# Which engine splits layer 0's self weight, and in which node tiles

## The edit

The high halves of parts 0 to 7 are made by ScalarE in node tiles 4 to 7, after groups 1 and 5 of each; the low halves of all eight by VectorE in the same tiles, after the one-hots of groups 3 and 7. GpSimd makes none and only adds counts. Tiles 8 and 9 split nothing.

```diff
@@ low_part
             eng.wait_ge(w_high, n * KT + k + 1)
+            if not isinstance(k, int):
+                apart(eng)
...
@@ gpsimd
-            def low_ws0(k, step):
...
-            adds(2)
-            pool.wait_ge(scale_ready, 3)
-            with pool.Fori(3, 6) as i:
-                adds(i)
-                for m in range(2):
-                    low_ws0(i - 3, m)
-            with pool.Fori(6, NG // LOT) as i:
+            with pool.Fori(2, NG // LOT) as i:
                 adds(i)
...
@@ scalar
-                        if splits == "ws0":
-                            if isinstance(t, int) and t == JT - 1:
-                                if g in (1, 3, 5):
-                                    split(splits, KT - 3 + g // 2)
-                            elif g == 6:
-                                split(splits, t - 4)
-                        elif splits and g in (1, 5):
+                        if splits and g in (1, 5):
                             split(splits, 4 * i - 8 + 2 * r + g // 4)
...
             with act.Fori(2, 4) as i:
                 panels(i, 0, "ws0")
-            panels(4, 0, "ws0")
+            panels(4, 0)
...
@@ vector
             with dve.Fori(2, JT // 2 - 1) as i:
                 for r in range(2):
-                    z_tile(i, r)
+                    z_tile(i, r, lambda g: low_part(dve, "ws0", 4 * i - 8 + 2 * r + g // 4) if g in (3, 7) else None)
...
-            z_tile(JT // 2 - 1, 0, lambda g: low_part(dve, "ws0", {1: 3, 7: 4}[g]) if g in (1, 7) else None)
-            z_tile(JT // 2 - 1, 1, lambda g: low_part(dve, "ws0", g // 2 + 4) if g in (2, 4, 6) else None)
+            for r in range(2):
+                z_tile(JT // 2 - 1, r)
```

More of the change, by code:

```diff
@@ L223, in gnn_kernel @@
         A_zeroed = sem("A_zeroed")
-        ws0_scaled = sem("ws0_scaled")
         dve_step = sem("dve_step")
```

## What the kernel has to compute

```python
def _sage_layer(h, edge_src, edge_dst, deg_inv, W_self, W_neigh, b):
    msg = h[edge_src]
    agg = jax.ops.segment_sum(msg, edge_dst, num_segments=h.shape[0])
    mean = agg * deg_inv[:, None]
    return h @ W_self + mean @ W_neigh + b
...
h = jax.nn.relu(_sage_layer(x, edge_src, edge_dst, deg_inv, W_self0, W_neigh0, b0))
out = _sage_layer(h, edge_src, edge_dst, deg_inv, W_self1, W_neigh1, b1)
...
x = _layernorm(x + out)
```

## Baseline

| what | value |
|---|---|
| median of 3 runs | 651.27 us |
| profiled execution | 652.46 us, span 650.8 us |
| TensorE busy | 611.5 us, 94% |
| VectorE busy | 466.0 us, 72% |
| ScalarE busy | 296.6 us, 46% |
| GpSimd busy | 147.7 us, 23% |
| one-hots, L1190 and L1192 | x320 each, mean 285 and 270 ns |
| eviction's low half on VectorE, L1266, in tiles 4 to 7 | mean 1220 ns |
| granted TensorE clock, mean | 0.987 |

### One profiled run, no edit

The page is one execution under the profiler, slowest core; times in us unless marked ns, Lnnn a source line. Parts: engine busy times, 40 slices in busy tenths (PEclk is TensorE's granted clock), DMA queues, the critical chain, the costliest instruction groups (busy, mean ns, idle before and its releaser), DMA issues.

```text
span 650.8 us, 11749 instructions
## 1 busy us (share of the span) xinstructions
PE 611.5 (94%) x3288; PEld 314.8 (48%) x3288; DVE 466.0 (72%) x1199; ACT 296.6 (46%) x528; POOL 147.7 (23%) x359
## 2 busy tenths in 40 slices
PE   3789999998999999999999799999999999999994
PEld 2644544443556656555555344444444443444441
DVE  7699678877766666287899976663376688677743
ACT  5583834454344444235667445443222212355542
POOL 4002447744355555300000000000043331000000
PEclk9799999999999999999999799999999999999998
DMA  8706000000000000055451100000435532511111
GB/s 327 267 0 259 1 4 1 0 1 2 0 2 1 0 0 1 23 211 191 137 173 44 34 0 1 1 1 2 166 125 194 193 125 71 221 65 64 66 65 57
DMA packets 14994, 50.37 MB, mean 77 GB/s; under 512 B 2489, under 2 KB 2649, under 8 KB 14945
## 3 DMA queue, kind: packets, MB, share of 16 engines
q1 hardware_dynamic: 14944, 49.77, 21.5%
HBM read 40.45 MB, written 9.31 MB: 76 GB/s over the span
## 4 chain that ended last, share of the span: by engine, by line
PE 72%; DVE 16%; DMA 4%; ACT 3%; issue 3%; SPq 1%; DVEq 0%; ACTq 0%
PE ps L808 25%; PE ps L711 16%; PE ps L845 13%; PE ps L683 13%; PE ps L603 3%; DMA ws<-in_L_gnn_W_neigh 3%; DVE xz L1434 2%; DVE scratch L1385 2%; DVE wn L323 1%; DVE hmx L1378 1%; DVE scratch L1392 1%; DVE xz L1218 1%; DMA ws<-in_L_gnn_W_self 1%; DVE table L1458 1%; SPq L397 1%
## 5 line engine op out<-in xcount | busy, mean ns | idle before, releaser
L808 PE MATMUL ps<-xz,wn 128*128 128x512 f16 x600 | 134.5, 384 | 6.7 <-DVE wn L1442 4.7
L517 POOL TENSOR_TENSOR A<-A,scratch 128x70 int32 x320 | 101.6, 338 | 145.4 <-ACT scratch L875 140.0
L683 PE MATMUL ps<-wn,xz 128*128 128x512 f16 x480 | 113.0, 378 | 2.8 <-DVE wn L323 1.4
L1190 DVE TENSOR_SCALAR lohot<-iota_lo,table 125x128 f16<-125x128 f16 x320 | 91.2, 285 | 33.4 <-PE ps L603 33.3
L711 PE MATMUL ps<-xz,ws 128*128 128x420 f16 (+1 forms) x576 | 113.1, 339 | 0.1
L875 ACT ACTIVATE scratch<-ps 128x280 uint16<-128x280 f32 x160 | 63.9, 404 | 101.7 <-PE ps L603 73.9
L808 PEld LDWEIGHTS ps<-xz,wn 128*128 128x128 f16 x600 | 59.0, 99 | 79.6 <-issue 10.1
L1192 DVE TENSOR_SCALAR scratch<-iota_q,table 125x140 f16<-125x140 f16 x320 | 86.4, 270 | 0.0
L750 PE MATMUL ps<-A,zh 128*128 128x420 f16 (+1 forms) x480 | 84.7, 340 | 0.0
L845 PE MATMUL ps<-wn,A 128*128 128x512 f16 x200 | 75.8, 379 | 0.0
L845 PE MATMUL ps<-ws,A 128*128 128x512 f16 x200 | 75.8, 379 | 0.0
(11 more groups left out here) (197 smaller groups left out, 662.3 us busy)
## 6 DMA issues: line engine op xcount, KB each, us to landing
ws<-in_L_gnn_W_neigh SPq DMA_DIRECT2D x16, 512.0 KB, 4.5
zh<-in_x SPq DMA_DIRECT2D x9, 512.0 KB, 8.7
scratch<-in_x SPq DMA_DIRECT2D x9, 512.0 KB, 3.2
ws<-in_L_gnn_W_neigh SPq DMA_DIRECT2D x4, 1024.0 KB, 18.6
ws<-in_L_gnn_W_self SPq DMA_DIRECT2D x4, 1024.0 KB, 8.8
ws<-in_L_gnn_W_self SPq DMA_DIRECT2D x8, 512.0 KB, 3.6
wn<-in_L_gnn_W_self SPq DMA_DIRECT2D x8, 512.0 KB, 4.8
partial<-scratch SPq DMA_DIRECT2D x8, 512.0 KB, 2.7
```

What stands on the lines that cost most here:

```text
L517: pool.tensor_tensor(a, a, stage32[0:TP, r, k], ALU.add).then_inc(chunk_added[k], 1)
L683: ins = pe.matmul(ps[0:TP, 2 * r + half, :], lhs(a, k, t), w[:, k, b, half * HD:(half + 1) * HD], start=(k == 0 and a == 0 and b == 0), st ...
L808: ins = pe.matmul(ps[:, b, :], slot[:, k, a, :], Tm[m][:, k, w, :], start=(m in (1, 2, 5) and k == 0 and a == 0 and w == 0), stop=(k == HK ...
L1190: dve.tensor_scalar(lohot[0:EP, r, k, :], iota_lo[0:EP, :], lo[0:EP, b, bass.ds(row + k * HR, 1)], None, ALU.is_equal)
```

## Timing with the edit

About level: a run takes 0.36% more time than it did.

The changed kernel took 653.4 us (median of 7 runs, 651.15 to 656.18) against 651.09 us before (7 runs, 650.46 to 651.47): a ratio of 1.0036, 95% interval 1.0019 to 1.0053. It became slower. Beside two later sets of runs of the kernel before, the ratio was 1.0049 (1.0034 to 1.0064) and 1.0034 (1.0018 to 1.0049).

The account below looks back on a forecast made before the run. TensorE was taken to bound the kernel in tiles 4 to 9. Stops of 5.1 us go, a 2.8 us gap comes: about 2.3 us gained, 0.4 us given back for late halves; 649.3 us, range 647.9 to 651.3.

Parts of the forecast that it names:

- The stops of tile 9 go: Start of tile 9 and three places inside it: TensorE's stops, 1.3 and 3.8 us, 5.1 us in all, disappear.
- Freeing GpSimd gives nothing: Tiles 4 to 9: GpSimd's products delay no count, so their removal gives nothing directly.
- VectorE can carry eight low parts in tiles 4 to 7: Tiles 4 to 7: with two low parts a tile takes VectorE 10.3 us, under TensorE's 11.4 us.
- A stop before tile 8 of 2.8 us: Before tile 8: last low part plus scalar chain delay the first count to 7.1 us instead of 4.27, a 2.8 us gap.
- Low parts in the loop come in time: Tiles 4 to 7: next count ready at 4.09 us, needed at 4.27, so no gap; 0.4 us allowed for late halves.
- The strongest way to slower: Tiles 4 to 7: one-hots at mean durations, VectorE 12.7 us a tile, TensorE loses 1.3 us in each; 654.2 us; slower 0.13.

## Review

### Why the prediction was wrong

It forecast 649.3 us, a gain, and the kernel became slower, 653.4 us. The main cause is that VectorE's low parts (the low half of one part of the weight each) ended too late in the loop over tiles 4 to 7 for the one-hots behind them: TensorE stopped seven times, 3.4 us in all, for which the prediction had set aside 0.4 us. The second cause is a term that the sum lacks, the fall of TensorE's clock behind the one large stop that had been forecast, 1.4 to 2.9 us more in three profiles. The steps one by one:

- **The stops of tile 9 go: right.** The prediction read 5.1 us of stops at the start of tile 9 and inside it. After the change there are none in tile 9. A kernel without any stop between tile 4 and the self weight's products covers that distance in 68.3 us against 73.4 us before, and took 645.12 us.
- **Freeing GpSimd gives nothing: right.** With GpSimd's three low halves moved to VectorE and all else as before, the kernel took 649.67 us beside 650.29 us, ratio 0.9996 (0.9987 to 1.0005).
- **VectorE can carry eight low parts in tiles 4 to 7: right.** With the same work, but the scalar chain moved behind the one-hots of tile 8 and the high halves made a group earlier, TensorE had no stop in these tiles.
- **A stop before tile 8 of 2.8 us: right in mechanism and size.** The last low part and the scalar chain stand in a row there, and the stop measured 3.0 us; from the releasing count to the first count of tile 8 it was 7.3 us, where the prediction had 7.1. It was the price that the prediction named (2.8 us). With only the scalar chain moved behind the one-hots of tile 8, the stop shrank to 0.2 us, the clock stayed up, and the kernel took 648.82 us.
- **What follows from the stop: missing.** The prediction gave the stop its length alone. Behind it TensorE's granted clock fell to the lower level: groups of counts took 2.75 us instead of 1.42, and 1.4 to 2.9 us more were lost in the three profiles of the changed kernel. That the standing still causes it was shown by filling it with twelve products whose values are dropped: the next count came as late, but the granted clock was 1.00 where it had been 0.87 and 0.93. The time fell to 650.08 and 650.22 us, against 652.25 us of the changed kernel beside the second; at least 1.3 us of these 2.0 belong to another stop, in layer 1, that was gone with these instructions too. So the fall of the clock is shown, and its size in the profiles, but not what it adds to the median. The Trainium skill says, on the page "TensorE: Matmul & The Clock Gate", section "What's actually happening", that the throttled clock is the default and that activity is what releases it; the traces agree, with six products in 1.46 us before the stop and in 2.76 us behind it. The stops of 1.1 us in tile 9 of the kernel before cost no clock.
- **Low parts in the loop come in time: the step that failed in the sum.** A low part waits for ScalarE's high half, which itself follows a count (TensorE's product of one-hots that opens a group), and the next one-hots stand behind it. In tile 9 of the kernel before, where the part numbers are constants, 4.09 us passed from the releasing count to the first count behind the low part. In tiles 4 to 7 there are 4.27 us for this, so the prediction saw no stop, and allowed 0.4 us in all for halves that come late in the loop. After the change the path took 4.67 to 4.96 us: seven stops, 3.4 us. Over the seven it grew by 4.7 us. Of these 3.0 come from the low part, which starts 0.43 to 0.50 us after its high half ends instead of 0.03; 0.8 from a later start of the high half on ScalarE, above all at the longest stop; and 0.9 lie between the start of the low part and the next count. The room of seven times 0.18 us, 1.3 us, goes off. With VectorE's loop written out the low parts that VectorE waited for started after 0.03 us, 0.5 us of the stops was left, and the kernel took 648.07 us. With the high halves made one group earlier the stops vanished altogether, and it took 649.29 us. What in the loop takes the time stays open; taking out the one extra semaphore instruction shortened the late start by 0.1 us.

The sum that the traces give is 3.0 us for the large stop, 3.4 for the small ones and 1.4 to 2.9 for the clock, less 5.1 for the stops that went: 2.7 to 4.2 us slower. The measured 2.3 us lies a little under it (2.0 and 3.2 us in two later sets of runs). That the clock falls less or not at all in some executions would account for that and for their spread (651.15 to 656.18 us), but it is not shown: no profile of the changed kernel without the fall was seen. The strongest way to slower that was named, VectorE too slow for its work, gave 654.2 us, near the time but by luck: it is not the cause.

### What to carry to other kernels

A stop of the engine that bounds the kernel has to be priced with the clock behind it: here 3.0 us of standing still cost up to 2.9 us more. Work moved to an engine's lead must be checked at the one place where that lead is needed for something else; moving the scalar chain by one tile turned a loss of 2.3 us into a gain of 1.75 us, and with the high halves one group earlier into 5.45 us. The latency that was read where addresses and wait values are constants (0.03 us) was not that of the loop that computes them (0.43 to 0.50 us): with 0.18 us of room on the whole path, that decided.

### What the runs showed of the hardware

GpSimd's products and VectorE's one-hots did not run side by side in the kernel before. GpSimd's and VectorE's timelines:

```profile
124.09 2.13 POOL L538 TENSOR_TENSOR ws<-ws  x1 [0.29 <-POOL ws L535]
```

```profile
124.41 1.86 DVE L1190 TENSOR_SCALAR lohot<-iota_lo,table 125x128 f16<-125x128 f16 x1
126.19 0.37 DVE L1192 TENSOR_SCALAR scratch<-iota_q,table 125x140 f16<-125x140 f16 x1
```

A one-hot of 0.24 us takes 1.86 us and ends as GpSimd's product ends (126.22); the three other one-hots that met such a product, of 1.21, 1.85 and 1.93 us, end within 0.05 us of its end too. The Trainium skill's page "SBUF — State Buffer", section "SBUF: two separate sides", says that GpSimd shares a pair of ports with VectorE, whose instructions need it in certain modes or with two inputs, and that the engine which comes first holds it for its whole instruction while the other waits; these rows agree. It cost the kernel nothing that could be measured: without the products it took 649.67 us beside 650.29 us, and TensorE's stops were the same.

In tiles 4 to 9 the lower clock came behind stops of 2.5 to 6.0 us of TensorE and not behind those of 1.1 us, and it did not last longer behind 6.0 us (one group) than behind 2.9 to 3.1 us (one to three groups). The length of the stop alone does not decide: behind one of 2.35 us a profile kept the full clock, while one of 2.06 us in layer 1 of the changed kernel lost it, with 42 products in 10.91 us that take 9.22 us in the kernel before:

```profile
554.13 10.91 PE L791 MATMUL ps<-xz,wn 128*128 128x512 f16 x42 [2.06 <-issue]
```
